# A decoder layer: the reciprocal roots of three layer norms as a power on GpSimd

## The edit

The square root (ScalarE), the reciprocal and the Newton step (VectorE) are taken out. VectorE writes `var + eps` into a column of its own for each norm, and GpSimd raises it to -0.5. In GpSimd's program the first root stands between the two halves of the value weights' low part, the second behind the low parts of the feed-forward weights, and the third at the end. The load of the square root's table goes in three places and that of the exponential in one; the silu's table is loaded behind the last exponentials.

```diff
-        epsb, sd, junk = sb("epsb", [1]), sb("sd", [3, 1]), sb("junk", [6, 1])
-        vh, y0, y1, m4, r4, rs2, RSTD = sb("vh", [1]), sb("y0", [1]), ...
+        epsb, junk = sb("epsb", [1]), sb("junk", [6, 1])
+        vh, half, m4, r4, rs2, RSTD = sb("vh", [3, 1]), sb("half", [1]), ...
...
@@ ScalarE @@
-            def root(n):
-
-                act.wait_ge(measured, n + 1)
-                act.activation(sd[:, n, :], mv[:, n, 1:2], ACT.Sqrt, bias=epsb[:]).then_inc(rooted, 1)
-
...
-            load_table(1, ACT.Sqrt)
...
-            root(0)
...
-            load_table(2, ACT.Exp)
...
-            load_table(3, ACT.Sqrt)
+            load_table(3, ACT.Silu)
...
-            root(1)
-            load_table(4, ACT.Silu)
...
-            act.wait_ge(rstd_done, 3)
+            act.wait_ge(rstd_done, 1)
...
-            load_table(5, ACT.Sqrt)
-            root(2)
...
@@ GpSimd @@
+            pool.memset(half[:], -0.5).then_inc(half_set, 1)
+
+            def root(n):
+
+                pool.wait_ge(measured, n + 1)
+                pool.tensor_tensor(RSTD[:, n, :], vh[:, n, :], half[:], ALU.pow).then_inc(rooted, 1)
+
+            pool.wait_ge(half_set, 1)
...
             pool.tensor_tensor(WVL[:, 0:2], WV[:, 0:2], WVH[:, 0:2].bitcast(F32), ALU.subtract).then_inc(wv_lo, 1)
+            root(0)
             pool.wait_ge(wv_lo, 1)
             pool.wait_ge(vc_ps, 2)
             pool.tensor_tensor(WVL[:, 2:4], WV[:, 2:4], WVH[:, 2:4].bitcast(F32), ALU.subtract).then_inc(wv_lo, 1)
...
                 pool.tensor_tensor(W13L[:, q], W13[:, q], W13H[:, q].bitcast(F32), ALU.subtract).then_inc(w13_lo, 1)
 
+            root(1)
             pool.wait_ge(loaded["a2"], 16)
...
                 pool.tensor_tensor(PA[:, q % 2, :], Hb[:, q, :], A2[:, 1, q, :], ALU.mult).then_inc(low_prods, 1)
+            root(2)
...
@@ VectorE @@
             def aggregate(n):
                 settle()
-                dve.bn_aggr(mv[:, n, :], st6[:, n].rearrange("p a b -> p (a b)")).then_inc(measured, 1)
-                dve.wait_ge(measured, n + 1)
-                mark(dve.tensor_scalar(vh[:], mv[:, n, 1:2], EPS, -0.5, ALU.add, ALU.mult))
+                link(dve.bn_aggr(mv[:, n, :], st6[:, n].rearrange("p a b -> p (a b)")))
+                dve.tensor_scalar(vh[:, n, :], mv[:, n, 1:2], EPS, None, ALU.add).then_inc(measured, 1)
 
             def rstd(n):
 
                 dve.wait_ge(rooted, n + 1)
-                link(dve.reciprocal(y0[:], sd[:, n, :]))
-                link(dve.scalar_tensor_tensor(out=y1[:], in0=y0[:], scalar=y0[:], in1=vh[:], op0=ALU.mult, op1=ALU.mult))
-                dve.scalar_tensor_tensor(out=RSTD[:, n, :], in0=y1[:], scalar=1.5, in1=y0[:], op0=ALU.add, op1=ALU.mult).then_inc(rstd_done, 1)
-                dve.wait_ge(rstd_done, (1, 2, 4)[n])
```

More of the change, by code:

```diff
@@ L109, in decoder_layer @@
         st6, mv = sb("st6", [3, 2, 6]), sb("mv", [3, 2])
-        epsb, sd, junk = sb("epsb", [1]), sb("sd", [3, 1]), sb("junk", [6, 1])
-        vh, y0, y1, m4, r4, rs2, RSTD = sb("vh", [1]), sb("y0", [1]), sb("y1", [1]), sb("m4", [1]), sb("r4", [1]), sb("rs2", [2]), sb("RSTD", [3, 1])
+        epsb, junk = sb("epsb", [1]), sb("junk", [6, 1])
+        vh, half, m4, r4, rs2, RSTD = sb("vh", [3, 1]), sb("half", [1]), sb("m4", [1]), sb("r4", [1]), sb("rs2", [2]), sb("RSTD", [3, 1])
         ONES, DG, RB = sb("ONES", [P]), sb("DG", [P]), sb("RB", [ROWS])
@@ L164, in decoder_layer @@
             sem("gu_ps"), sem("silu_done"), sem("h_done"), sem("hf_ps"), sem("hft_out"), sem("down_ps"))
-        dch, ach, busy_set, eps_set, b13_cleared = sem("dve_chain"), sem("act_chain"), sem("busy_set"), sem("eps_set"), sem("b13_cleared")
+        dch, ach, busy_set, eps_set, half_set, b13_cleared = sem("dve_chain"), sem("act_chain"), sem("busy_set"), sem("eps_set"), sem("half_set"), sem("b13_cleared")
         block = ctx.enter_context(nc.Block())
```

## The program it belongs to

```python
def _layernorm(x, axis=-1, eps=1e-05):
    m = jnp.mean(x, axis=axis, keepdims=True)
    v = jnp.var(x, axis=axis, keepdims=True)
    return (x - m) / jnp.sqrt(v + eps)
...
    # x, ctx: (16, 64, 512) float32
    x = _layernorm(x + _L0_attn_ref(x), axis=-1)
    x = _layernorm(x + _L0_xattn_ref(x, ctx_4096, L0_xattn_Wq, ...), axis=-1)
    x = _layernorm(x + _L0_ffn_ref(x, L0_ffn_w1q, ...), axis=-1)
    return x
```

## Where the time went without the edit

| | |
|---|---|
| timed runs, median (lowest to highest), us | 85.33 (82.45 to 88.43), 3 runs |
| span of the profiled execution, slowest core (core 5), us | 83.9 |
| spans of the cores, us | 78.4 to 83.9 |
| mean granted TensorE clock, core 5 | 0.934 of full speed |
| busy: TensorE / VectorE / ScalarE / GpSimd | 83% / 59% / 58% / 45% |
| chain that ended last: TensorE / VectorE / DMA / ScalarE | 34% / 25% / 19% / 8% |
| table loads on ScalarE | 6, 7.7 us together, 1283 ns each |

### Profiler output for the unedited kernel

How to read it: one execution, slowest core, us unless ns; L and a number is a source line. 1 busy time by engine, 2 the same in 40 slices (tenths; PEclk the granted TensorE clock), 3 DMA queues, 4 the chain that set the end, 5 groups by cost and what they waited for, 6 DMA issues and landing times.

```text
span 83.9 us, 1333 instructions; the slowest of 8 cores (78.4 to 83.9 us)
## 1 busy us (share of the span) xinstructions
PE 69.7 (83%) x457; PEld 59.8 (71%) x457; DVE 49.9 (59%) x146; ACT 48.5 (58%) x116; POOL 37.5 (45%) x20
## 2 busy tenths in 40 slices
PE   4943999993099899999998999999999999999200
PEld 1232989590088599999895996978997799998000
DVE  1030039710948559432434899899996781999970
ACT  1501075703995495398999779999000678679010
POOL 7600000000044523999999794599991000890000
PEclk9999579999655799999999999999999999999998
DMA  0988999989999999999999976000000000000003
GB/s 11 230 231 226 289 335 302 305 103 202 416 387 286 278 337 275 328 359 317 341 284 317 228 266 244 2 0 0 0 8 0 0 0 0 0 0 0 0 0 125
DMA packets 4029, 14.75 MB, mean 176 GB/s; under 512 B 428, under 2 KB 1580, under 8 KB 3756
## 3 DMA queue, kind: packets, MB, share of 16 engines
q1 hardware_dynamic: 3464, 14.22, 56.5%
q10 hardware_dynamic: 560, 0.46, 2.1%
HBM read 14.42 MB, written 0.26 MB: 175 GB/s over the span
## 4 chain that ended last, share of the span: by engine, by line
PE 34%; DVE 25%; DMA 19%; ACT 8%; issue 5%; SPq 4%; DVEq 0%
DMA ROWSB<-in_xN 19%; PE bank L226 10%; PE bank L427 5%; PE bank L286 4%; SPq L172 4%; DVE OTL L829 4%; PE bank L308 3%; DVE PT L804 2%; DVE OTH L820 2%; DVE OTL L827 2%; ACT bank L570 2%; PE bank L249 2%; ACT WOH L552 2%; DVE PX L797 2%; PE bank L331 2%
## 5 line engine op out<-in xcount | busy, mean ns | idle before, releaser
L652 POOL TENSOR_TENSOR WOL<-WO,WOH 128x1536 fp32r<-128x1536 f32 x4 | 13.8, 3452 | 2.7 <-ACT WOH L552 2.4
L637 POOL TENSOR_TENSOR WKVR<-WKV,WVH 128x768 fp32r<-128x768 f32 x1 | 1.8, 1812 | 20.7 <-DVE PR L749 20.7
L487 ACT ACT_TABLE_LOAD x6 | 7.7, 1283 | 1.8 <-issue 1.8
L226 PE MATMUL bank<-XT,WQ 128*128 128x128 f32 x72 | 8.5, 275 | 0.0
L226 PEld LDWEIGHTS bank<-XT,WQ 128*128 128x128 f32 x72 | 8.3, 192 | 0.0
L664 POOL TENSOR_TENSOR PA<-Hb,A 128x344 f32<-128x344 f32 x3 | 3.6, 1226 | 8.5 <-DVE Hb L892 8.5
L286 PE MATMUL bank<-IT,PR 128*128 128x128 f32 (+1 forms) x12 | 3.8, 503 | 3.4 <-DVE PR L749 3.4
L656 POOL TENSOR_TENSOR W13L<-W,WKVR 128x688 fp32r<-128x688 f32 (+1 forms) x2 | 6.3, 3148 | 0.1
L331 PE MATMUL bank<-WOH,OTH 128*128 128x256 f32 x24 | 6.3, 298 | 0.0
L286 PEld LDWEIGHTS bank<-IT,PR 128*128 128x128 f32 x12 | 3.1, 331 | 4.4 <-issue 4.0
L647 POOL TENSOR_TENSOR BS<-B,BS 32x2752 fp32r<-32x2752 f32 x1 | 6.1, 6053 | 0.1
(11 more groups left out here) (172 smaller groups left out, 182.9 us busy)
## 6 DMA issues: line engine op xcount, KB each, us to landing
WQ<-in_wqT SPq DMA_DIRECT2D x4, 768.0 KB, 18.3
WO<-in_woT SPq DMA_DIRECT2D x4, 768.0 KB, 26.1
W<-in_w SPq DMA_DIRECT2D x1, 1376.0 KB, 29.7
A<-in_a SPq DMA_DIRECT2D x1, 1376.0 KB, 10.9
WKV<-in_wkT SPq DMA_DIRECT2D x1, 768.0 KB, 8.7
WKV<-in_wvT SPq DMA_DIRECT2D x1, 768.0 KB, 10.7
W<-in_w2T SPq DMA_DIRECT2D x1, 768.0 KB, 27.3
IT<-in_inv SPq DMA_DIRECT2D x1, 512.0 KB, 13.7
```

The lines of the kernel that those rows point to most:

```text
L226: ins = pe.matmul(dst[:, m * P:(m + 1) * P], wts[:, k, m * P:(m + 1) * P], act[:, k, :], start=i == 0, stop=i == KD - 1)
L487: act.activation(junk[:, n, :], epsb[:], func)
L652: pool.tensor_tensor(WOL[:, v], WO[:, v], WOH[:, v].bitcast(F32), ALU.subtract).then_inc(wo_lo, 1)
```

## Forecast, written ahead of the run

Only the final norm's serial root, scaling and store were taken as bare, the other roots as hidden. About -0.3 us from the 85.33 us median, drawn slightly toward the shorter profiled span, gave 84.8 us, range 82.2 to 87.3 us.

## Measured

New time over old: 1.0207, so slower.

| | before | with the change |
|---|---|---|
| timed runs, median (lowest to highest), us | 84.63 (82.45 to 88.43), 4 runs | 84.76 (84.34 to 85.04), 4 runs |
| ratio to before, with its 95% interval | | 1.0207 (1.0113 to 1.0302) |
| timed a second time, median, us | 83.44, 19 runs | 84.70, 10 runs |
| ratio, second time | | 1.012 (1.0067 to 1.0172) |
| profiled execution: span, its own time, us | 83.9, not recorded | 82.8, 85.04 |

The ratios leave disturbed runs out, so they can say slower where the two medians of all runs hardly differ. The change made the kernel about 1.2% slower by the better-measured second comparison (1.012 x 83.44 - 83.44 = 1.0 us, with 0.6 to 1.4 us as its interval); the first, with few runs, says 1.1 to 3.0%.

What follows compares the result with a forecast made beforehand.

Steps and rivals of the forecast that it cites:

- hidden too: First norm: GpSimd's second half of the value weights' low part starts up to 1 us later, costing nothing; next operation starts at 32.88 us.
- The slack of the first norm: First norm: TensorE runs sixteen query products from 29.03 to 31.05 us before the row of roots, so the waits pass through them.
- an earlier root gains nothing: First norm: TensorE reaches the row of roots only after its sixteen products, so having the root sooner saves no time.
- The last norm: Final norm, aggregate to scaling: 0.96 us in place of 1.22, a gain of 0.26 us; the only bare root.
- The line through two larger subtractions: GpSimd two-input operations, 1.81 us for 768 elements a partition and 1.27 for 512, extrapolated to about 0.2 us at one.
- The second norm: Low-rank factors ready at 69.27 us, used by TensorE at 69.75: 0.48 us of slack takes up a somewhat late root.
- the table loads: ScalarE: four loads go from stretches where it waits for others; each worth 1.28 us of its time, none of the end.
- The rival for slower, a power of 2 us: GpSimd power of 2 us or more: final norm loses 1.4 us, second about 1.1, giving 87.8 us; slower by over 2%: 0.10.

## Review

### Why the prediction was wrong

The forecast was a small gain of 0.3 us; measured was a loss of about 1.0 us (ratio 1.012, interval 1.0067 to 1.0172; the first timing had 1.0207). The time forecast, 84.8 us, lay on the measured median of 84.76 us by luck: its base was the median of three runs that spread over 6 us, 85.33 us, where 19 later runs of the kernel before had 83.44. The direction was wrong.

**The main cause.** The change puts the first norm's root between two GpSimd subtractions of 128x768 elements. The second of them used to start 0.56 us ahead of the aggregate on seven of the eight cores and was over before VectorE wrote the diagonal matrix of roots; now it starts as soon as the root is done, 0.07 us ahead of that diagonal, which is the next step on the path to TensorE. The diagonal, a tensor_scalar of 128x128 from SBUF to SBUF, then took 1.82 us in place of 0.28, and ended with the subtraction. TensorE got its row of roots 3.03 us after the aggregate's start in place of 1.93, and stood idle for 1.07 us. The stretch from TensorE's first queries to the end of the attention grew from 36.04 to 37.15 us by it, 1.11 us, and that is all of the loss that the traces show; the last norm gave 0.16 us back. With GpSimd made to wait for the diagonal, and nothing else changed, the diagonal took 0.29 us and the same stretch went from 37.15 back to 35.86 us. With the root put behind both subtractions it came 0.75 us later, yet the diagonal took 0.29 us and the stretch 36.37 us, so a late root is not what cost. The Trainium skill states a rule for this in "SBUF — State Buffer", section "Who interferes with whom": a tensor_scalar in a two-port mode and a GpSimd operation need the same pair of ports, and the later one is blocked for the whole of the other's instruction. The traces agree with it: the subtraction began first, and the diagonal ended 0.07 to 0.10 us after it, whether the root took 0.56 us or, with a cheap subtraction in its place, 0.19. What the runs show by themselves is the holding and when it ends; that the ports are the reason is the Trainium skill's rule.

**The step that failed: "hidden too".** The prediction saw that the second subtraction would start later, up to 1 us, and called that hidden because GpSimd's next operation came much later, at 32.88 us. That operation did stay unhurt: with the change GpSimd stood idle for 2.29 us ahead of it. The delay was 1.56 us on seven of the cores, but its size was not the trouble. What was not asked is what VectorE does while the subtraction runs, so the sum had no term for the diagonal, where 1.1 us were lost. The kernel before held the hint: a scalar_tensor_tensor on 128x1 elements of its Newton step took 0.50 us on core 0 beside that very subtraction (0.41 us on core 5, the slowest), ending 0.02 us after it, and 0.22 us at the last norm, where GpSimd was idle. Timeline before, core 5 at the first norm and core 0 at the last:

```profile
29.61 0.41 DVE L696 SCALAR_TENSOR_TENSOR y<-y,vh 128x1 f32<-128x1 f32 x1
```

```profile
76.13 0.22 DVE L696 SCALAR_TENSOR_TENSOR y<-y,vh 128x1 f32<-128x1 f32 x1
```

**The slack of the first norm was read from the wrong core.** The prediction took the profile's slowest core, where TensorE was busy with the sixteen products until 31.05 us, 0.5 us after the diagonal was written. On that core the granted clock was 0.54 of full speed from 23 to 29 us, near the lower of its two levels (1.2 GHz), after 3.44 us in which TensorE did nothing, so its products began 0.92 us after the aggregate. On the other seven cores the clock was at the upper level (2.4 GHz) and they began 0.05 to 0.06 us before it. There the row of roots started 1.99 us after the first product and waited for the diagonal (its weights were loaded 0.12 us after the diagonal's end); on the slowest core it started 1.86 us after it, and waited for the products. So on seven cores a delay of the diagonal cost its whole length, and "an earlier root gains nothing" was wrong too: with the root on GpSimd and GpSimd made to wait for the diagonal, the row of roots started 1.86 us after the first product on all cores, and the stretch was 35.86 us, 0.18 us shorter than before the change and as on the slowest core before (35.82 us). Of the 0.18 us the earlier row is 0.13; the rest is not explained. These two rows show the clock of the slowest core and of core 0 over their matching stretches (columns: window, its length, busy time of TensorE, its weight loads, VectorE, ScalarE and GpSimd with counts, granted clock, DMA share, GB/s):

```profile
23.00:29.00 6.00, 5.77 (x18) 4.42 (x18) 4.01 (x13) 3.72 (x4) 2.62 (x2) 0.54 1.02 316
```

```profile
20.50:24.30 3.80, 3.60 (x19) 2.44 (x19) 3.61 (x11) 3.76 (x4) 2.38 (x2) 1.00 1.04 380
```

**The last norm was right in mechanism and off in size.** The power was put at 0.35 us and the handovers at 0.25. They measured 0.55 and about 0.15 (1.06 - 0.21 - 0.15 - 0.55). The time from the aggregate to the scaling was forecast as 0.96 us and was 1.06, so the gain was 0.16 us in place of 0.26. The line through two larger subtractions, 0.2 us at one element, was right for a subtraction: it took 0.19 us. The power costs 0.36 us more.

**The second norm and the table loads were right.** The prediction gave the low-rank factors behind the second root 0.48 us of slack, and the table loads no worth for the end. The factors were ready 0.62 us before their use, and the stretch from the end of the attention to the last aggregate was 14.89 us on the slowest core in both profiles. Four of six table loads, 1.28 us each, and the three square roots left ScalarE with 6.6 us less busy time (48.5 to 41.9 us), and neither that stretch nor the one from the first queries on became shorter by it.

**The rival for slower, a power of 2 us, did not happen.** The power measured 0.55 us; the loss came from its neighbour. Its price was also summed too high: 1.4 us less the 0.48 us of slack leaves 0.9 us at the second norm, where the prediction had 1.1.

### What to carry to other kernels

When work on GpSimd is moved in time, look at what VectorE does in its new place, not only at who reads its result: here a 1.8 us subtraction off the path cost 1.1 us on it, and one wait that keeps it behind the critical VectorE operation gave 1.29 us of the stretch back. Read slack on several cores before trusting it, since the slowest core may owe its slack to its own low clock. Time taken from an engine that waits for others (6.6 us of ScalarE) is no gain until a row on the path becomes shorter.

### What the runs showed of the hardware that was not expected

- Which VectorE operations a GpSimd subtraction from SBUF held up: a tensor_scalar of 128x128 between SBUF tensors was held (1.82 us in place of 0.28), and a scalar_tensor_tensor on 128x1 with SBUF operands too (0.50 in place of 0.22). A tensor_scalar on 128x1 (0.15 us) and a reciprocal on 128x1 (0.16 us), both beside the same subtraction on core 0 before, took what they took at the last norm with GpSimd idle. A tensor_tensor with one input in SBUF and one from a bank of TensorE's results was not held either: two took 0.75 us beside the subtraction and 0.75 us without it.
- GpSimd raised 128x1 elements to a power in 0.55 to 0.57 us and subtracted as many in 0.19 us. Counting from the end of `var + eps` to the start of VectorE's scaling, the power's way took 0.66 us at the last norm.
- The stretch from the first queries to the end of the attention repeated within 0.05 us over eight cores with the change (37.12 to 37.17 us), while its start differed by 3.0 us between the cores (23.80 to 26.76), and by 5.7 us in the kernel before (23.29 to 29.03).
